# The second products of the last three feed-forward tiles, ordered by token tile

**Trace summary.** One profiled execution on the slowest core, in us unless ns is written; L12 is line 12 of the kernel. 1 busy time (PEld: TensorE's weight loads), 2 busy tenths in 40 slices (PEclk: granted clock), 3 DMA queues, 4 the chain that ended last, 5 costly groups with the idle time before them and its releaser, 6 DMA issues.

```text
span 700.0 us, 11125 instructions
## 1 busy us (share of the span) xinstructions
PE 633.1 (90%) x3382; PEld 397.7 (57%) x3382; DVE 552.6 (79%) x688; ACT 364.3 (52%) x658; POOL 246.0 (35%) x305
## 2 busy tenths in 40 slices
PE   3967999999999999998999999999999697999994
PEld 2655555554565555555655556655555344688883
DVE  5378899989999999997998999899999835333334
ACT  5355655565656555664555565556556413333332
POOL 2212453236322642264223632263222404422223
PEclk9998999999999999999999999999999899799998
DMA  8037798988888889888888888888887982133211
GB/s 285 1 78 203 202 220 207 250 210 200 215 242 200 216 212 231 224 200 201 204 227 202 209 220 246 199 197 216 204 202 179 253 234 93 31 97 104 99 60 60
DMA packets 54938, 128.37 MB, mean 183 GB/s; under 512 B 15840, under 2 KB 19424, under 8 KB 54624
## 3 DMA queue, kind: packets, MB, share of 16 engines
q1 hardware_dynamic: 44128, 101.97, 56.3%
q10 hardware_dynamic: 10752, 25.70, 14.3%
HBM read 23.80 MB, written 1.05 MB: 35 GB/s over the span
## 4 chain that ended last, share of the span: by engine, by line
PE 57%; DVE 18%; issue 8%; SPq 7%; DMA 4%; ACT 3%; ACTq 2%; DVEq 1%; POOL 1%; POOLq 0%
PE tail L855 14%; PE slot L827 12%; DVE st L681 8%; PE tail L752 8%; PE slot L752 7%; PE slot L906 6%; SPq L350 6%; PE slot L914 6%; DVE prob L671 5%; DMA pt<-st 2%; PE tail L862 2%; ACT prob L533 2%; ACTq L569 2%; DMA wq_raw<-in_wq 1%; PE slot L786 1%
## 5 line engine op out<-in xcount | busy, mean ns | idle before, releaser
L533 ACT ACTIVATE prob<-prob,negmax 128x896 f32<-128x896 f32 x224 | 233.8, 1044 | 213.0 <-DVE negmax L671 195.9
L671 DVE CUSTOM_DVE_ANT_0 prob<-slot,lower,negmax_old 128x896 f32<-128x896 f32 x224 | 249.0, 1149 | 42.1 <-PE slot L827 30.0
L681 DVE STREAM_TRANSPOSE st<-prob 128x1792 f32<-128x1792 f32 x112 | 228.6, 2041 | 3.5 <-DMA pt<-st 3.2
L855 PE MATMUL tail<-pt,val 128*64 128x512 f32 x784 | 185.2, 607 | 7.1 <-ACT outT_sb L553 5.7
L827 PE MATMUL slot<-k_hi,q_hi 64*128 64x448 f32 x448 | 95.3, 416 | 18.7 <-DVE negmax L671 15.3
L855 PEld LDWEIGHTS tail<-pt,val 128*64 128x64 f32 x784 | 51.5, 138 | 103.0 <-issue 94.6
L827 PEld LDWEIGHTS slot<-k_hi,q_hi 64*128 64x128 f32 x448 | 43.9, 184 | 86.3 <-issue 76.9
L827 PE MATMUL slot<-k_hi,q_lo 64*128 64x448 f32 x448 | 84.3, 364 | 0.0
L827 PE MATMUL slot<-k_lo,q_hi 64*128 64x448 f32 x448 | 84.1, 363 | 0.0
L430 POOL TENSOR_TENSOR total<-total,alpha 128x8 f32<-128x8 f32 x28 | 5.8, 207 | 196.8 <-ACT alpha L573 196.8
L443 POOL TENSOR_TENSOR k_lo<-k_raw,k_hi 128x896 fp32r<-128x896 f32 x27 | 57.1, 2115 | 3.9 <-POOL k_hi L440 0.2
(11 more groups left out here) (112 smaller groups left out, 814.2 us busy)
## 6 DMA issues: line engine op xcount, KB each, us to landing
pt<-st SPq DMA_DIRECT2D x672, 112.0 KB, 3.0
pt<-st ACTq DMA_DIRECT2D x224, 112.0 KB, 3.3
w_raw<-in_w SPq DMA_DIRECT2D x32, 256.0 KB, 2.8
x_raw<-in_x SPq DMA_DIRECT2D x13, 448.0 KB, 4.0
mask_raw<-in_mask SPq DMA_DIRECT2D x7, 448.0 KB, 4.7
mt_raw<-in_mt SPq DMA_DIRECT2D x2, 512.0 KB, 8.2
wq_raw<-in_wq SPq DMA_DIRECT2D x2, 512.0 KB, 8.7
wo_raw<-in_wo SPq DMA_DIRECT2D x1, 1024.0 KB, 6.6
```

Source lines behind the costliest of these rows:

```text
L533: nc.scalar.activation(unit, unit, ACT.Exp, bias=negmax[:, p, u:u + 1], scale=-1.0, accum_out=psumrow[:, p, u:u + 1]).then_inc(exp_done, 1)
L671: nc.vector.tensor_tensor_reduce(out=prob[:, i % 2, h].rearrange("p (b n) -> p b n", b=2), in0=slot[:, j, :, :HALF], in1=lower[:, i].rearr ...
L681: nc.vector.transpose(st[:, g].rearrange("p b k (t i) -> p k b t i", t=2)[:, :, :, t2], prob[:, i % 2].rearrange("p h (k b i) -> p (h k) b ...
L855: last = nc.tensor.matmul(outT[DH * h:DH * h + DH], val[:, val_at(i, parity ^ (p < 0)), head(p, h)], moving, start=(i == 0), stop=(i == KT ...
```

**Timings so far.**

| | before |
|---|---|
| median of 3 runs (lowest to highest) | 700.93 us (700.62 to 702.13) |
| the profiled execution's own time, and its span | 701.8 us, 700.0 us |
| TensorE (PE) busy | 633.1 us, 90% |
| VectorE (DVE) busy | 552.6 us, 79% |
| ScalarE (ACT) busy | 364.3 us, 52% |
| GpSimd (POOL) busy | 246.0 us, 35% |
| PE busy from 607 to 688 us | all of it, granted clock 1.00 |
| PE waits on hid_lo after 500 us | 0.4 us, once |

**Task.**

```python
q = (M @ Wq.T).reshape(e, h, dh).transpose(1, 0, 2)
k, v = jnp.split(x @ Wkv.T + bkv, 2, axis=-1)      # then by head
sim = jnp.where(mask, jnp.einsum('hid,hjd->hij', q, k) * dh ** (-0.5), -1000000000.0)
out = jnp.einsum('hij,hjd->hid', jax.nn.softmax(sim, axis=-1), v)
out = out.transpose(1, 0, 2).reshape(e, h * dh) @ Wo.T + bo
m = layer_norm(out + M)
ffn = jax.nn.relu(m @ W1.T + b1) @ W2.T + b2        # W1: 2048 x 512, W2: 512 x 2048
z = layer_norm(ffn + m)
```

**Patch.** The last hidden tile gets split buffers of its own, for the hidden units and for the second weights. TensorE's loop ends one turn (two tiles) earlier. After it come up(14) and up(15) back to back, then down(13) and down(14) of token tiles 0 and 1, then down(15) of token tiles 0 and 1, and then all three downs of token tile 2 and of token tile 3. ScalarE no longer waits for down(13) before it splits the last tile's second weights. The number of matmuls is the same.

```diff
+        hid2_end = [sb("hid_end_hi", [P, E], F32R), sb("hid_end_lo", [P, E], F32R)]
+        w22_end = [sb("w2_end_hi", [P, DM], F32R), sb("w2_end_lo", [P, DM], F32R)]
...
+        def is_last(n):
+            return isinstance(n, int) and n == FT - 1
+
+        def hid_split(n, j, part):
+            return hid2_end[part][:] if is_last(n) else hid2[part][:, j]
+
+        def w2_split(n, j, part):
+            return w22_end[part][:] if is_last(n) else w22[part][:, j]
...
-                    if not isinstance(n, int) or n > 0:
+                    if not isinstance(n, int) or 0 < n < FT - 2:
                         act.wait_ge(down_done, n)
                     down_weights_hi(n + 1, 1 - j)
...
             for t in range(QT):
-                dve.wait_ge(down_done, FT + t)
+                dve.wait_ge(down_done, FT - 2 + t)
                 layer_norm(t, slot[:, t // 2, t % 2], 2 * (QT + t))
...
-            def down(n, j, first, last_one):
+            def down(n, j, t, first, last_one):
+                for i, (a, b) in enumerate(TERMS):
+                    last = nc.tensor.matmul(slot[:, t // 2, t % 2], hid_split(n, j, a)[:, P * t:P * t + P], w2_split(n, j, b),
+                                            start=first and i == 0, stop=last_one and i == len(TERMS) - 1)
+                return last
+
+            def down_tiles(n, j, first=False):
                 pe.wait_ge(w2lo, n + 1)
                 pe.wait_ge(hidlo, n + 1)
                 for t in range(QT):
-                    for i, (a, b) in enumerate(TERMS):
-                        last = nc.tensor.matmul(slot[:, t // 2, t % 2], hid2[a][:, j, P * t:P * t + P], w22[b][:, j],
-                                                start=first and i == 0, stop=last_one and i == len(TERMS) - 1)
-                    if last_one or t == QT - 1:
-                        last.then_inc(down_done, 1)
+                    last = down(n, j, t, first, False)
+                last.then_inc(down_done, 1)
 
             up(0, 0)
             up(1, 1)
-            down(0, 0, True, False)
-            with pe.Fori(2, FT - 1, 2) as i:
+            down_tiles(0, 0, True)
+            with pe.Fori(2, FT - 3, 2) as i:
                 up(i, 0)
-                down(i - 1, 1, False, False)
+                down_tiles(i - 1, 1)
                 up(i + 1, 1)
-                down(i, 0, False, False)
-            down(FT - 1, 1, False, True)
+                down_tiles(i, 0)
+            up(FT - 2, 0)
+            up(FT - 1, 1)
+            pe.wait_ge(w2lo, FT - 1)
+            pe.wait_ge(hidlo, FT - 2)
+            down(FT - 3, 1, 0, False, False)
+            down(FT - 3, 1, 1, False, False)
+            pe.wait_ge(hidlo, FT - 1)
+            down(FT - 2, 0, 0, False, False)
+            down(FT - 2, 0, 1, False, False)
+            pe.wait_ge(w2lo, FT)
+            pe.wait_ge(hidlo, FT)
+            for t in range(QT):
+                if t >= 2:
+                    down(FT - 3, 1, t, False, False)
+                    down(FT - 2, 0, t, False, False)
+                down(FT - 1, 1, t, False, True).then_inc(down_done, 1)
```

More of the change, by code:

```diff
@@ L477, in hidden_lo @@
                 pool.wait_ge(hidhi, i + j + 1)
-                nc.gpsimd.tensor_tensor(hid2[1][:, j], hid[:, j], hid2[0][:, j], ALU.subtract).then_inc(hidlo, 1)
+                nc.gpsimd.tensor_tensor(hid_split(i + j, j, 1), hid[:, j], hid_split(i + j, j, 0), ALU.subtract).then_inc(hidlo, 1)
             def inv_deviation(t, before):
@@ L582, in down_weights_hi @@
                 act.wait_ge(w2_in[j], (n - j) * 8 + 16)
-                nc.scalar.copy(w22[0][:, j], w2_raw[:, j]).then_inc(w2hi, 1)
+                nc.scalar.copy(w2_split(n, j, 0), w2_raw[:, j]).then_inc(w2hi, 1)
             def layer_scale(t, before, done):
@@ L714, in down_weights_lo @@
                 dve.wait_ge(w2hi, n + 1)
-                nc.vector.tensor_tensor(w22[1][:, j], w2_raw[:, j], w22[0][:, j], ALU.subtract).then_inc(w2lo, 1)
+                nc.vector.tensor_tensor(w2_split(n, j, 1), w2_raw[:, j], w2_split(n, j, 0), ALU.subtract).then_inc(w2lo, 1)
             up_weights_lo(0, 0)
@@ L735, in hidden_hi @@
                 dve.wait_ge(hid_f32, n + 1)
-                nc.vector.tensor_copy(hid2[0][:, j], hid[:, j]).then_inc(hidhi, 1)
+                nc.vector.tensor_copy(hid_split(n, j, 0), hid[:, j]).then_inc(hidhi, 1)
                 if not isinstance(n, int) or n + 2 < FT:
```

**Estimate beforehand.** The prediction took VectorE's last layer norm, 1.53 us a token tile, to bound the end; starting tile 3 at 691.40 instead of 693.83 us gave 700.93 - 2.43 = 698.5 us, range 697.7 to 700.0 us.

**After the run.** The kernel needs nearly the same time, 0.28% less.

| | before | after |
|---|---|---|
| median of 20 runs each (lowest to highest) | 702.51 us (700.52 to 706.40) | 700.77 us (697.79 to 702.82) |
| ratio after to before, 95% interval | | 0.9972 (0.9960 to 0.9985) |
| span of the profiled execution | 700.0 us | 698.4 us |
| first product of down(0) | 606.86 us | 607.79 us |
| from there to the end of the span | 93.14 us | 90.61 us |

The kernel became faster by 0.28%, with an interval of 0.15% to 0.40%. The kernel before itself came out 1.6 us higher than in the three runs known at the time of the prediction (702.51 against 700.93 us); those three are the first of the 20.

The account below looks back on a forecast made before the run.

Parts of the forecast that it names:

- TensorE's work is only moved, and no new wait for the last hidden tile arises: End of feed-forward block: 12 matmuls move behind token tile 0's release, tile 15 comes 2.80 us earlier, TensorE ends unchanged.
- VectorE starts the token tiles at 686.44, 687.97, 689.5 and 691.40 us: Last layer norm: VectorE takes 1.53 us a tile and starts tile 3 at 691.40 instead of 693.83 us.
- The step from a tile's first product to VectorE's start (1.03 us): Last stage: VectorE starts 1.03 us after a token tile's first product of tile 15, used for its start times.
- The gain is 2.43 us, 0.35%: End of the kernel: all after VectorE's start on token tile 3 is the same chain, so time falls by 2.43 us.
- 700.93 - 2.43 = 698.5 us, with a range of 697.7 to 700.0 us: Whole kernel: 2.43 us off the earlier time of 700.93 us; chance 0.82 for faster by over 0.2%.
- A gap at the loop's new exit, or a fall of the clock, giving 702.3 us: Rival, TensorE's last 24 matmuls: at 0.391 us each, 3.8 us more; chance 0.04 for slower by over 0.2%.

**Why the prediction was right about the mechanism and wrong about the time.**

The main cause of the measured gain: TensorE hands the first token tile to VectorE 2.81 us earlier in the stage and the last at the same moment. When TensorE stops, one layer norm (about 1.5 us each) is left for VectorE; before, two were left and a third was under way. From the first product of the feed-forward block's down(0) to the end, the profiled span takes 93.14 us before and 90.61 us after. The cause is shown by runs: with the old order and everything else of the change kept, that stretch took 93.14 us; with the new order and VectorE held until the last token tile it took 95.24 us; with two hidden tiles gathered by token tile instead of three it took 91.62 us.

- *TensorE's work is only moved, and no new wait for the last hidden tile arises: right.* The prediction put the first product of tile 15 2.80 us earlier, at 685.4 us. Counted from down(0), it came 2.81 us earlier (686.33 - 607.79 = 78.54 us against 688.21 - 606.86 = 81.35 us). TensorE's last matmul began 83.95 us after down(0), against 83.98 us before. Its wait for the last tile is under 0.1 us in both kernels.
- *VectorE starts the token tiles at 686.44, 687.97, 689.5 and 691.40 us: right to 0.2 us.* Set to the same start of down(0), which came 0.93 us later in the profile after, they began at 686.43, 687.98, 689.50 and 691.24 us. The last was 0.16 us earlier than forecast. The step from a tile's first product to VectorE's start (1.03 us) was read off a product that came after a wait; for the last token tile it was 0.90 us. Of the 0.13 us, 0.06 us are products that follow each other without a wait; for the rest, VectorE's start 0.43 instead of 0.50 us after the third product, no run shows the reason. TensorE itself was 0.03 us earlier.
- *The gain is 2.43 us, 0.35%: right for the stage, and not contradicted by the launches.* The stage gained 2.53 us. The launches gave a ratio of 0.9972, with an interval that is 0.15% to 0.40% of gain. The medians lie 1.74 us apart; whether the rest is chance or a small cost in the earlier stages stays open, since the launches scatter too much. The kernel with the old order and all else kept, at a ratio of 0.9996 (0.9977 to 1.0015), shows no such cost above 0.15%.
- *700.93 - 2.43 = 698.5 us, with a range of 697.7 to 700.0 us: wrong, and this is the step that failed.* The gain was taken off the median of three runs as if that were the kernel's level. Those three lay between 700.62 and 702.13 us. With 17 more, the runs of the same kernel lay between 700.52 and 706.40 us with a median of 702.51 us, so the base was 1.6 us too low. From 702.51 us the same sum gives 700.08 us; 700.77 us was measured. In a later session the same kernel had 703.48 us. The upper end of the range left 1.5 us above the forecast, less than the error of the base alone, while the gain of the stage was off by 0.1 us.
- *A gap at the loop's new exit, or a fall of the clock, giving 702.3 us: did not come.* TensorE is busy without a gap from the first product of down(0) until its short wait for tile 15 before 686.33 us, and the granted clock from 607 to 688 us is 1.00 in both profiles. The price of this rival was too low: its 0.391 us a matmul is a mean over a row in which the clock rose (granted clock 0.50 from 600 to 602 us, 1.00 from 604 us on), and at the lower level alone a matmul takes 0.46 us (four take 1.85 us from 599.65 us on with VectorE held back), which makes 5.5 us more for 24 matmuls and not 3.8 us.

The scatter of the base can be seen in part. Up to the feed-forward block the instructions are the same in all five profiled kernels, yet up(0) began anywhere between 598.53 us (the kernel before) and 600.13 us (the kernel after); with one profile of each kernel, chance and cost can't be told apart there. From there to the first product of down(0), the same 24 matmuls took 7.10 to 8.71 us. Two things make this difference. In three of the five profiles, the slowest among them, TensorE waited 0.40 to 0.45 us for the low part of hidden tile 0, for a reason that the last section shows. Without that wait the stretch took 7.10 to 8.31 us, and these 1.2 us are the clock. The windows of the kernel with VectorE held back (8.71 us) show it (time, then the busy time of PE, PEld, which is the weight load, DVE, ACT and POOL with instruction counts, then PEclk, the granted TensorE clock, DMA share and GB/s):

```profile
599.70:604.50 4.80, 4.80 (x12) 3.74 (x13) 0.53 (x1) 0.00 (x0) 2.09 (x2) 0.50 0.01 3
602.00:604.00 2.00, 2.00 (x6) 1.57 (x5) 0.00 (x0) 0.00 (x0) 0.00 (x0) 0.50 0.00 0
604.00:606.00 2.00, 2.00 (x8) 1.57 (x7) 0.13 (x1) 0.85 (x2) 0.00 (x0) 0.72 0.00 0
```

The same view of the kernel with the old order (7.10 us, no wait):

```profile
600.00:602.00 2.00, 2.00 (x5) 1.61 (x6) 0.54 (x1) 0.00 (x0) 2.00 (x2) 0.50 0.03 8
602.00:604.00 2.00, 2.00 (x9) 1.59 (x8) 0.00 (x0) 0.00 (x0) 0.10 (x1) 0.77 0.00 0
604.00:606.00 2.00, 2.00 (x10) 1.64 (x9) 0.81 (x2) 1.62 (x3) 0.39 (x1) 1.00 0.00 0
```

In both, up(0) begins at the lower level of 1.2 GHz (granted clock 0.50, a matmul every 0.46 us), after a stretch with the first layer norm in which TensorE was busy only in part (from 590.0 to 599.5 us for 6.23 us in the first, 4.61 us in the second). It reaches 2.4 GHz between 602 and 604 us in the second, and between 604 and 606 us in the first. The Trainium skill, page "TensorE: Matmul & The Clock Gate", section "What's actually happening", says that the moment of this rise varies from run to run; these profiles agree. The moment of the rise alone is worth 1.2 us here, half of what the change brings. The wait and the rise both lie ahead of the first product of down(0), so the 93.14 and 90.61 us are free of them.

**What to carry to other kernels.**

Where a fast producer feeds a slower consumer at the end of a kernel, the end is set by how early the first piece is handed over, until the producer's last piece plus one consumer step becomes the limit. Reordering within an accumulation can buy that without work for TensorE, at the price of a few buffers, as long as work that does not depend on the last input covers the time in which that input is prepared. Here 12 matmuls (2.80 us) covered a split that takes 2.53 us from ScalarE's start to GpSimd's end. Judge a gain of some tenths of a per cent by the time from a fixed instruction to the end of the trace, which agreed with its forecast to 0.1 us, and don't forecast an absolute time from three runs without leaving room for their level.

**What the runs showed of the hardware that was not expected.**

The low part of the last tile's weights (VectorE) and the low part of tile 14's hidden units (GpSimd), both a difference of two SBUF tiles, now start within 0.01 us of each other, and one waits for the other inside its recorded time. In the kernel after VectorE lost, as its timeline shows:

```profile
682.08 1.29 POOL L489 TENSOR_TENSOR hid_lo<-hid,hid_hi 128x512 fp32r<-128x512 f32 x1 [4.21 <-DVE hid_hi L747]
682.09 1.83 DVE L726 TENSOR_TENSOR w_end_lo<-w_raw,w_end_hi 128x512 fp32r<-128x512 f32 x1
```

In the kernel with the layer norm held back, GpSimd lost:

```profile
682.66 1.85 POOL L489 TENSOR_TENSOR hid_lo<-hid,hid_hi 128x512 fp32r<-128x512 f32 x1 [4.21 <-DVE hid_hi L747]
682.67 0.69 DVE L726 TENSOR_TENSOR w_end_lo<-w_raw,w_end_hi 128x512 fp32r<-128x512 f32 x1
```

Undisturbed, the two take 0.69 and 1.30 us; the loser took 1.14 us more on VectorE and 0.55 us more on GpSimd. The Trainium skill, page "SBUF — State Buffer", section "Who interferes with whom", says that a VectorE instruction with two SBUF inputs contends with a GpSimd instruction that reads SBUF, and that the later one blocks fully; the traces agree in the main, since the loser ended 0.55 us (VectorE) and 1.15 us (GpSimd) after the winner, a little under its undisturbed time. Which one came first the recorded starts don't show: in the second pair GpSimd's is earlier by 0.01 us, and GpSimd lost. Of the four profiles with the new buffers, VectorE lost in two and GpSimd in two. At this place it cost nothing: in the kernel after, VectorE was through at 683.92 us and had its next work, the high part of tile 15, only at 684.38 us. The slack is 0.46 us.

A pair of the same kind meets at the start of the feed-forward block in all five profiles, that of the kernel before too: the low part of hidden tile 0 on GpSimd, and the low part of a tile of the first weights on VectorE. There it does cost time when GpSimd loses. The kernel before, where GpSimd lost and TensorE then waited 0.44 us to begin down(0):

```profile
604.88 0.69 DVE L711 TENSOR_TENSOR w_lo<-w_raw,w_hi 128x512 fp32r<-128x512 f32 x1
604.88 1.83 POOL L478 TENSOR_TENSOR hid_lo<-hid,hid_hi 128x512 fp32r<-128x512 f32 x1 [4.22 <-DVE hid_hi L736]
...
606.86 0.47 PE L914 MATMUL slot<-w_hi,hid_hi 128*128 128x512 f32 x1 [0.44 <-POOL hid_lo L478]
```

The kernel with the old order, where VectorE lost and TensorE did not wait:

```profile
605.61 1.30 POOL L489 TENSOR_TENSOR hid_lo<-hid,hid_hi 128x512 fp32r<-128x512 f32 x1 [3.51 <-DVE hid_hi L747]
605.62 1.84 DVE L722 TENSOR_TENSOR w_lo<-w_raw,w_hi 128x512 fp32r<-128x512 f32 x1
```

GpSimd lost there before, after and with VectorE held back, with waits of 0.44, 0.45 and 0.40 us; VectorE lost with the old order and with two tiles gathered, and TensorE did not wait. No edit changes the instructions at this place, and what decides who loses stays open.
